# Two graph layers on one core: one-hots ahead of scores, a shared addend made earlier, totals cleared on ScalarE and added by TensorE

## The edit

In layer 0, VectorE's step now forms the next one-hots and their destination scores ahead of the scores of the chunk before, and TensorE's step turns the scores ahead of the maxima. GpSimd adds node features and the bias `b2` for all seven groups right after the last gather of layer 0, while the pipeline empties, into a buffer `hs` that is free then; in the drain one addition per group is left of two. GpSimd's first merge now waits until VectorE's has finished. The totals are cleared for layer 1 by two ScalarE copies of a zero column instead of a VectorE and a GpSimd memset, and VectorE's first addition to the totals in layer 1 waits for them. In the last drain nothing is merged: TensorE multiplies both totals with the identity into the same PSUM, two matmuls in place of one transpose.

```diff
         @block.gpsimd
             L = layers[0]
-            g.wait_ge(L["join_done"], 1)
+            g.wait_ge(s_x, 32)
+            g.wait_ge(s_w, 160)
+            for t in range(NG):
+                g.tensor_tensor(hs[:, t * GT:(t + 1) * GT, :], xs[:, t * GT:(t + 1) * GT, :],
+                                b2b[:, :].unsqueeze(1).to_broadcast([P, GT, D]), ALU.add).then_inc(s_root, 1)
+            g.wait_ge(L["merged_0"], 1)
             merge(L, 1, D + 1)
             for t in range(NG):
                 if t >= 2:
                     g.wait_ge(L["centred"], t - 1)
-                g.tensor_tensor(v3(summed[t % 2]), xs[:, t * GT:(t + 1) * GT, :], b2b[:, :].unsqueeze(1).to_broadcast([P, GT, D]),
-                                ALU.add).then_inc(L["sum_ready"], 1)
-                g.wait_ge(L["sum_ready"], 2 * t + 1)
+                g.wait_ge(s_root, t + 1)
                 g.wait_ge(L["xn_ready"], t + 1)
-                g.tensor_tensor(summed[t % 2], summed[t % 2], share[t % 2], ALU.add).then_inc(L["sum_ready"], 1)
+                g.tensor_tensor(v3(summed[t % 2]), hs[:, t * GT:(t + 1) * GT, :], v3(share[t % 2]), ALU.add).then_inc(L["sum_ready"], 1)
                 merge(L, t + 2, D + 1)

-            g.wait_ge(L["merged"], NG - 1)
-            g.wait_ge(L["merged_0"], 1)
-            g.memset(acc[1][:, :], 0.0).then_inc(L["rows_done"], 1)
             g.wait_ge(L["h_stored"], 16 * NG)
             gather(layers[1], htab, z1, D, s_sum_h_eh)

             L = layers[1]
-            g.wait_ge(L["join_done"], 1)
-            merge(L, 1, P)
             for t in range(NG + 2):
...
-                merge(L, t + 2, P)

         @block.scalar
+            act.wait_ge(L["merged"], NG - 1)
+            act.wait_ge(L["merged_0"], 1)
+            for t in acc:
+                act.activation(t[:, :], zero[:, :].to_broadcast([P, ACCW]), ACT.Copy).then_inc(L["rows_done"], 1)

         @block.tensor
             def step0(m, u):
                 sums(L, m, u, 5, z0, NZ, D + 1)
+                k, _, _, s2, _ = lagged(m, u, 2)
+                if live(m, k):
+                    pe.wait_ge(s_score_spread, k + 1)
+                    if late(m, k - 1):
+                        pe.wait_ge(L["max_done"], k - 1)
+                    for i in range(TPC):
+                        last = pe.matmul(bank(s2, i * P, (i + 1) * P), eb[:, i * P:(i + 1) * P], ident[:, :], start=True, stop=True)
+                    last.then_inc(s_score_turned, 1)
                 k, _, _, s2, _ = lagged(m, u, 3)
...
                 fac_products(L, m, u, 3)
-                k, _, _, s2, _ = lagged(m, u, 2)
-                if live(m, k):
-                    pe.wait_ge(s_score_spread, k + 1)
...
             join_products(L)
+            pe.wait_ge(L["join_done"], 1)
             for t in range(NG):
-                wait_merged(L, t)
                 if t >= 2:
                     pe.wait_ge(L["share_ready"], t - 1)
                 for i in range(GT):
-                    last = pe.transpose(ps[:, t % 2 * 1024 + i * P:t % 2 * 1024 + (i + 1) * P], merged[t % 2][:, i * P:(i + 1) * P], ident[:, :])
+                    for h in range(2):
+                        last = pe.matmul(ps[:, t % 2 * 1024 + i * P:t % 2 * 1024 + (i + 1) * P],
+                                         acc[h][:, (t * GT + i) * P:(t * GT + i + 1) * P], ident[:, :], start=h == 0, stop=h == 1)
                 last.then_inc(L["n_product"], 1)

         @block.vector
             def add_windows(L, m, u, lag, rows_):
...
+                if L is layers[1] and isinstance(k, int) and k == 0:
+                    dve.wait_ge(layers[0]["rows_done"], 2)
             def step0(m, u):
                 add_windows(L, m, u, 6, D + 1)
-                k, s4, _, s2, _ = lagged(m, u, 2)
...
-                    dve.scalar_tensor_tensor(es[:, s4 * SPC:(s4 + 1) * SPC], ubb[:, sl], 0.2, ubb[:, sl], ALU.mult, ALU.max).then_inc(s_score, 1)
...
-                    scans(L, m, u, 3, bank(s2), bank(s2))
-
-                k, s4, _, s2, _ = lagged(m, u, 1)
-                if live(m, k):
+                k, s4, _, s2, _ = lagged(m, u, 1)
+                if live(m, k):
                     if late(m, k - 3):
+                        dve.wait_ge(layers[0]["onehot_ready"], (k - 3) * SPC)
                     apart(dve)
                     reach, *first = chunk_meta(dve, k, 3)
...
+                k, s4, _, s2, _ = lagged(m, u, 2)
...
+                    dve.scalar_tensor_tensor(es[:, s4 * SPC:(s4 + 1) * SPC], ubb[:, sl], 0.2, ubb[:, sl], ALU.mult, ALU.max).then_inc(s_score, 1)
+                k, s4, _, s2, n2 = lagged(m, u, 4)
+                if live(m, k):
+                    dve.wait_ge(s_max_turned, k + 1)
...
+                    scans(L, m, u, 3, bank(s2), bank(s2))
...
             def join_halves(L, rows_, chain):
...
+                if L is layers[1]:
+                    return
                 dve.tensor_tensor(merged[0][0:rows_, :], acc[0][0:rows_, 0:GT * P], acc[1][0:rows_, 0:GT * P],
                                   ALU.add).then_inc(L["merged_0"], 1)
...
-            dve.wait_ge(L["merged"], NG - 1)
-            dve.memset(acc[0][:, :], 0.0)
             chain(dve.memset(bndM[:, :], -BIG))
...
-            dve.wait_ge(L["rows_done"], 1)
             dve.sem_inc(L["layer_done"], 1)
```

More of the change, by code:

```diff
@@ L133, in gnn_kernel @@
         tiny = sb("tiny", [P, 1])
+        zero = sb("zero", [P, 1])
         W1b = sb("W1b", [D + 1, D + 1])
@@ L305, in gnn_kernel @@
         s_out = sem("out_stored")
-        NCONST = 20
+        s_root = sem("root_plus_bias")
+        NCONST = 21
         s_apart = sem("apart")
@@ L455, in _ @@
             g.iota(iota_i[:, :], pattern=[[1, P]], base=0, channel_multiplier=0).then_inc(s_const, 1)
-            for t, value in ((ones[:, :], 1.0), (tiny[:, :], 1e-30), (WRd[:, :], 0.0), (bndM[:, :], -BIG), (neg[0][:, CH:CH + 1], 0.0),
+            for t, value in ((ones[:, :], 1.0), (zero[:, :], 0.0), (tiny[:, :], 1e-30), (WRd[:, :], 0.0), (bndM[:, :], -BIG), (neg[0][:, CH:CH + 1], 0.0),
                              (neg[1][:, CH:CH + 1], 0.0), (neg[2][:, CH:CH + 1], 0.0), (neg[3][:, CH:CH + 1], 0.0), (W1b[:, :], 0.0), (xs[:, NT - 1, :], 0.0),
@@ L1042, in step0 @@
                 add_windows(L, m, u, 6, D + 1)
+                k, s4, _, s2, _ = lagged(m, u, 1)
+                if live(m, k):
+                    if late(m, k - 3):
+                        dve.wait_ge(layers[0]["onehot_ready"], (k - 3) * SPC)
+                    apart(dve)
+                    reach, *first = chunk_meta(dve, k, 3)
+                    mine = us[:, s2 * SPC:(s2 + 1) * SPC]
+                    with dve.If(reach < NW):
+                        dve.tensor_tensor(ohn[s4], iota[:, 0:NW].unsqueeze(1).to_broadcast([P, SPC, NW]),
+                                          table(relC, k).unsqueeze(2).to_broadcast([P, SPC, NW]), ALU.is_equal).then_inc(s_sdst_edge, 1)
+                        dve.wait_ge(s_sdst_edge, k * SPC + 1)
+                        both = junk.rearrange("p (i h w) -> p h i w", h=2, w=NW)
+                        for h in range(2):
+                            dve.tensor_tensor(both[:, h, :, :], ohn[s4].rearrange("p (i h) w -> p h i w", h=2)[:, h, :, :],
+                                              sdst[:, ds(first[h], NW)].unsqueeze(1).to_broadcast([P, TPC, NW]), ALU.mult).then_inc(s_sdst_edge, 1)
+                        dve.wait_ge(s_sdst_edge, k * SPC + 3)
+                        dve.tensor_reduce(mine, junk.rearrange("p (s w) -> p s w", w=NW), AX.X, ALU.add).then_inc(s_sdst_edge, SPC - 3)
+                    with dve.Else():
+                        at_ = chunk_meta(dve, k, 1 + SPC)[1:]
+                        for s in range(SPC):
+                            if not (isinstance(k, int) and k == 0 and s < 2):
+                                dve.wait_ge(s_sdst_edge, k * SPC + s - 1)
+                            dve.scalar_tensor_tensor(junk[:, s % 2 * P:(s % 2 + 1) * P], iota[:, :], relT[:, ds(k * SPC + s, 1)],
+                                                     sdst[:, ds(at_[s], P)], ALU.is_equal, ALU.mult,
+                                                     accum_out=mine[:, s:s + 1]).then_inc(s_sdst_edge, 1)
                 k, s4, _, s2, _ = lagged(m, u, 2)
@@ L1182, in neighbours @@
                 if t >= 2:
-                    dve.wait_ge(L["sum_ready"], 2 * (t - 1))
+                    dve.wait_ge(L["sum_ready"], t - 1)
                 chain(dve.tensor_tensor(v3(share[t % 2]), nb[:, :, 0:D], spread(rden), ALU.mult))
@@ L1194, in _ @@
                 dve.wait_ge(L["w2_product"], q + 1)
-                dve.wait_ge(L["sum_ready"], 2 * (q + 1))
+                dve.wait_ge(L["sum_ready"], q + 1)
                 chain(dve.tensor_tensor(y, summed[q % 2], bank(4 + q % 2, 0, GT * D), ALU.add))
```

## The program it belongs to

```python
# layer 0: attention; bias is 5 for edges of type 0; e is leaky_relu of the scaled score
e = leaky_relu((s_src[src] + s_dst[dst] + bias) / 8, 0.2)
exp_e = exp(e - segment_max(e, dst)[dst])
alpha = exp_e / (segment_sum(exp_e, dst)[dst] + 1e-9)
h_neigh = segment_sum((x @ W1.T + b1)[src] * alpha[:, None], dst)
h = leaky_relu(x + h_neigh + (x * h_neigh) @ W2.T + b2, 0.2)
x = layernorm(x + h)
# layer 1: a softmax per feature over the edges of each node
h = x @ Wfc.T
eh = edge_attr @ Wfcr.T
alpha = segment_softmax(eh, dst)
agg = segment_sum(alpha * (h[src] + eh), dst)
x = layernorm(x + relu(where(deg > 0, agg + h @ loop_W, h)))
```

## Baseline

| | value |
|---|---|
| median of 3 runs | 4271.43 us (4269.62 to 4271.99) |
| the profiled execution's own time | 4277.75 us |
| span of its trace | 4275.9 us |
| GpSimd (POOL) busy | 3160.3 us, 74% |
| TensorE (PE) busy | 3039.4 us, 71% |
| VectorE (DVE) busy | 2447.9 us, 57% |
| ScalarE (ACT) busy | 592.7 us, 14% |
| mean granted TensorE clock | 0.587 of full |
| chain that ended last | POOL 72%, issue 23%, DVE 2%, PE 1% |

### Its profile

How to read it: one execution, slowest core, us unless ns; L and a number is a source line. 1 busy time by engine, 2 the same in 40 slices (tenths; PEclk the granted TensorE clock), 3 DMA queues, 4 the chain that set the end, 5 groups by cost and what they waited for, 6 DMA issues and landing times.

```text
span 4275.9 us, 61506 instructions
## 1 busy us (share of the span) xinstructions
PE 3039.4 (71%) x15384; PEld 2714.2 (63%) x15385; DVE 2447.9 (57%) x5289; ACT 592.7 (14%) x1493; POOL 3160.3 (74%) x3300
## 2 busy tenths in 40 slices
PE   4666666666666666666678878778778778878784
PEld 3666666666666566566667767667666667766663
DVE  6555555555555555555675555555555555555555
ACT  0000000000000000000121111111111111111111
POOL 7777777777777777777457777777777777777775
PEclk6555555555555555555576666766666666676765
DMA  5222222222222222222033333333333233333221
GB/s 141 41 42 41 41 41 40 41 41 40 42 40 41 41 41 41 40 41 41 15 70 67 65 67 67 64 67 67 64 67 67 64 67 67 64 67 67 64 62 23
DMA packets 402729, 232.19 MB, mean 54 GB/s; under 512 B 291875, under 2 KB 349956, under 8 KB 402053
## 3 DMA queue, kind: packets, MB, share of 16 engines
q0 software_dynamic: 103168, 107.50, 15.1%
q1 hardware_dynamic: 296694, 119.26, 10.9%
q10 hardware_dynamic: 2446, 1.76, 0.2%
HBM read 222.94 MB, written 5.30 MB: 53 GB/s over the span
## 4 chain that ended last, share of the span: by engine, by line
POOL 72%; issue 23%; DVE 2%; PE 1%; DMA 0%; ACT 0%; DVEq 0%; SPq 0%; POOLq 0%
POOL zring L472 72%; PE ps L774 0%; DVE arena L1269 0%; PE ps L715 0%; DVE small L1152 0%; DVE hh L899 0%; DMA big<-in_x_dram 0%; PE ps L879 0%; DVE small L1151 0%; POOL arena L486 0%; DVE arena L1132 0%; POOL arena L517 0%; DVEq L327 0%; DVE arena L1198 0%; DVE arena L1163 0%
## 5 line engine op out<-in xcount | busy, mean ns | idle before, releaser
L472 POOL DMA_INDIRECT zring<-xtab,srcT x1612 | 1539.7, 955 | 500.8 <-issue 491.2
L472 POOL DMA_INDIRECT zring<-htab,srcT x1612 | 1528.1, 948 | 512.0 <-issue 491.3
L715 PE MATMUL ps<-arena,big 128*128 128x32 f32 x3232 | 622.8, 362 | 234.7 <-DVE accB L1023 135.6
L715 PEld LDWEIGHTS ps<-arena,big 128*128 128x128 f32 x3232 | 600.7, 286 | 273.5 <-issue 273.5
L715 PE MATMUL ps<-arena,zring 128*65 128x32 f32 x3232 | 395.5, 297 | 340.1 <-issue 237.1
L735 PE MATMUL ps<-ident,arena 128*128 128x2 f32 x1616 | 377.2, 355 | 355.5 <-DVE arena L995 355.5
L715 PEld LDWEIGHTS ps<-arena,zring 128*65 128x65 f32 x3232 | 370.9, 229 | 397.0 <-issue 397.0
L735 PEld LDWEIGHTS ps<-ident,arena 128*128 128x128 f32 x1616 | 359.9, 328 | 382.5 <-DVE arena L995 335.5
L993 DVE TENSOR_TENSOR_SCAN ps<-neg,arena,ps 128x512 f32<-128x512 bf16 x402 | 518.0, 1289 | 52.5 <-issue 16.7
L995 DVE TENSOR_TENSOR_SCAN arena<-neg,ps 128x512 f32<-128x512 bf16 x404 | 493.1, 1220 | 13.8
L699 PEld LDWEIGHTS ps<-drop,pick 128*128 128x128 f32 x1616 | 374.0, 301 | 173.6 <-issue 173.6
(11 more groups left out here) (170 smaller groups left out, 2593.8 us busy)
## 6 DMA issues: line engine op xcount, KB each, us to landing
neg<-negd SPq DMA_DIRECT2D x808, 64.0 KB, 2.6
big<-in_edge_attr_dram SPq DMA_DIRECT2D x202, 128.0 KB, 2.7
zring<-xtab,srcT POOLq DMA_INDIRECT x1612, 2.5
zring<-htab,srcT POOLq DMA_INDIRECT x1612, 2.5
arena<-in_edge_attr_dram SPq DMA_DIRECT2D x200, 128.0 KB
big<-sdd SPq DMA_DIRECT2D x1, 3136.0 KB, 11.4
htab<-hh SPq DMA_DIRECT2D x7, 224.0 KB, 2.4
big<-in_x_dram SPq DMA_DIRECT2D x1, 1372.0 KB
```

What stands on the lines that cost most here:

```text
L472: g.indirect_dma_start(zz[k % NZ][:, s, 0:w], None, tab[:, :], bass.IndirectOffsetOnAxis(ap=srcT[:, k * SPC + s:k * SPC + s + 1], axis=0)) ...
L715: last = pe.matmul(bank(5 + s % 2, 0, NW)[0:rows_, :], lhs[b][:, s, 0:rows_], oh[s2][:, s, 0:NW], start=s < 2, stop=s >= SPC - 2)
```

## On the chip

About level: a run takes 0.16% less time than it did.

The changed kernel takes 4265.07 us (median of 22 runs, 4261.39 to 4267.83) against 4271.45 us (22 runs) for the kernel before: 6.4 us less, a ratio of 0.9984 with a 95% interval of 0.9979 to 0.9990. The profiled execution took 4265.64 us, its span is 4263.8 us.

What follows compares the result with a forecast made beforehand. GpSimd's gathers were taken to pace both layers, leaving only the drains to change: minus 2, 1.9, 5.9 and 0.7 us, summed to minus 10.5, in the first, plus 0.5 in the second, giving 4261.5 us, range 4254 to 4268.

Steps and rivals of the forecast that it cites:

- the term for the early additions: First drain: GpSimd's seven additions of features and bias, beside VectorE, take back 2 us of the new order's gain.
- the gathers pace both loops: Both layers: 1612 GpSimd gathers of 955 ns set the pace; shorter TensorE or VectorE steps gain nothing in the loops.
- case against: Clock stays 1.2 GHz, last drain some 12 us later; layer 0 gathers 6 ns longer, 10 us: 4283 us; slower 0.05.
- Minus 2 us from the new order, net of the early additions: First drain: earlier scores and moved one-hots gain about 4 us, GpSimd's seven additions take back 2.
- minus 4 and plus 2: First drain: about 4 us gained by the new order, 2 us lost to GpSimd's additions beside VectorE.
- Minus 1.9 us at the first merge: First drain: VectorE's first merge, 3.01 us beside GpSimd's, would take about 1.1 us alone.
- Minus 5.9 us for the memset: First drain: GpSimd's 5.43 us memset, which held a 128x7 operation for 6.10 us, leaves the path.
- minus 0.7 us for fewer collisions: First drain: GpSimd's additions collide less often, 0.7 us gained.
- ScalarE's clears, away from the path,: Layer 1: two clears, some 10 us, end well before the first addition to its totals.
- Plus 0.5 us for the last drain: Last drain: first group about 1 us later, later waits vanish, clock rises in part; 0.5 us lost.
- The 7.2 us put down for a product at 1.2 GHz: Last drain: TensorE's 28 instructions per group take about 7.2 us at 1.2 GHz, about half at 2.4 GHz.

## Afterwards

### Why the prediction was right in its direction and 3.6 us off in its size

The prediction was 4261.5 us, between 4254 and 4268; measured are 4265.07 us, a gain of 6.4 instead of 10. The gain has one main cause: GpSimd no longer clears totals in the first drain. Its 5.43 us memset had held a VectorE operation on 128x7 elements for 6.10 us on the path to layer 1; with the change it takes 0.76 us, and with the two memsets put back the stretch from VectorE's first merge of the two totals to layer 1's first gather grew from 75.6 and 76.3 to 80.9 us. Two smaller parts came on top, 1.9 us at the first merge and about 1.4 us in the last drain, and one part was given back, 1.2 us between the last gather of layer 0 and the first merge. These make 6.7 to 7.4 us; the rest of up to 1 us lies within what the loops vary from trace to trace. That the forecast came as near as 3.6 us is in part luck: the term for the early additions was 3.3 us too good and that for the last drain 1.9 us too bad.

- **That the gathers pace both loops** held: before and after, layer 0 spends 2026 to 2030 us and layer 1 2015 to 2019 us in 1612 gathers each. A gain in the loops was not to be had. What the prediction kept for its case against, that moved VectorE work lengthens gathers, is real: a gather that starts beside VectorE's 128x256 one-hot operation took 1.17 instead of 0.94 us. What this makes between the two orders isn't settled. On one chip the layer 0 gathers spanned 2026.2 us before and 2027.4 us after, no more apart than two traces with the same layer 0 code (2027.4 and 2028.7 us). On another chip three kernels with the new order spanned 2027.1 to 2027.5 us and one with the old order 2021.8, so that there, with the additions in the drain in both, the old order was the faster by 1.5 us.
- **Minus 2 us from the new order, net of the early additions**, was the step that failed. It was made of minus 4 and plus 2. The first term was right: with the additions in the drain the new order shortens the stretch from the last gather to the first merge from 30.5 to 26.4 us. The second was mis-sized: seven GpSimd additions one behind the other cost 5.3 us and not 2, since VectorE got no turn between them. A 128x1 operation took 7.19 us, the length of the whole row. With nothing but a wait between the additions it took 0.72 us, and the stretch 27.1 instead of 31.7 us. The prediction had put these 2 us down without working them out from a duration.
- **Minus 1.9 us at the first merge** held to the tenth: it took 1.09 us instead of 3.01, and TensorE's first product followed 1.14 us after its start instead of 3.06.
- **Minus 5.9 us for the memset** held in kind; 4.6 to 5.3 us was measured. The held operation still took 0.76 us beside a GpSimd addition, where 0.17 us is usual, and the stretch from the first merge to layer 1 varies by 0.9 us among the traces without the memset (75.4 to 76.3 us). The minus 0.7 us for fewer collisions doesn't show: with the additions back in the drain the stretch was 75.4 us, no longer than without.
- **ScalarE's clears, away from the path,** held: they take 11 us and end 23 us before VectorE's first addition to the totals of layer 1. Layer 1's gathers wait for the store of the last group, as before, and span no more than before (2015.2 against 2016.1 us on one chip).
- **Plus 0.5 us for the last drain** had the wrong sign. The first group came later, as forecast (first reciprocal 6.2 us after the join of the halves instead of 5.5). But TensorE worked through the first 56 instructions without a pause, its granted clock rose from 0.50 to 1.00 in their course, and from then on a product of 28 took 3.3 to 3.4 us, but for one of 4.97 us when the clock fell to 0.50 again, all inside VectorE's 6 us a group; the waits of the reciprocals, 1.4 us in three groups, vanished. The 7.2 us put down for a product at 1.2 GHz were too much besides: 18 instructions took 3.92 us at that clock, which makes about 6.1 us for 28 (my estimate). From the last gather to the end it takes 76.7 instead of 78.3 us on one chip, and with the merges put back 77.9.

So the case against the forecast, TensorE staying at 1.2 GHz for the whole last drain, did not come about, and by the estimate of 6.1 us a product it would have cost little, while the step that looked harmless, work moved into the shadow of a pipeline's end, was the one that cost. With that step alone undone the kernel took 4259.03 us on a chip where the kernel before took 4266.53.

What stays open is why the old order's loop took 2021.8 us on one chip and 2026.2 us, in the kernel before, on another. Neither of the two programs was profiled on both chips, so chip and program aren't separated; the kernel before was 3.9 us faster on the first of these chips too. The changed kernel wasn't run there. From the run with the additions in the drain there (4259.0 us) and the 5.3 us that the early ones cost, I estimate 4264.3 us for it, and then its gain there would be only 2 us.

### What to carry to other kernels

Work of GpSimd moved into the shadow of a stage can still hold VectorE operations that read only SBUF, and one that takes 0.2 us alone can take 7 us on the critical chain; look in the timeline for a 128x1 or 128x7 operation of several microseconds and for what GpSimd does beside it. Give long fills to ScalarE where it has time, as here, and where GpSimd has to do a row of operations beside a busy VectorE, put a wait between them, so that VectorE gets its turn. In a kernel paced by gathers, count what a new order gives after the last gather only, look whether it lengthens the gathers, and measure on more than one chip when a few us out of 4000 are at stake.

### What the runs showed of the hardware that was not expected

A row of GpSimd operations without a gap held a VectorE operation for all seven, 7.19 us, and a wait between them, which left gaps of about 0.08 us, brought this down to 0.72 us. GpSimd's gathers that started during a 0.43 us VectorE operation on 128x256 elements were lengthened, one from 0.94 to 1.17 us. In the table by stretches the granted clock of TensorE was 0.50 before and 1.00 after in layer 0's loop, with as many instructions in a like busy time (columns: PE busy, PEld, DVE, ACT, POOL, then the clock):

```profile
500.00:1000.00 500.00, 324.99 (x1781) 304.35 (x1780) 278.31 (x742) 47.21 (x149) 378.95 (x398) 0.50 0.22 41
```

```profile
500.00:1000.00 500.00, 313.99 (x1765) 303.78 (x1766) 277.34 (x740) 47.46 (x149) 379.00 (x398) 1.00 0.22 41
```

Of the changed kernel's 22 runs ten had a mean clock near 0.59 and twelve near 0.83, with medians of 4264.4 and 4265.3 us: in this loop of short products between waits the granted clock made no more than 1 us of difference, unlike in the last drain, where a product of 28 instructions takes 5.54 us while it rises and 3.3 to 3.4 us at 1.00.
